# The second half of a first load moves to ScalarE's DMA queue

**Profile.** One profiled execution on the slowest core, in us unless ns is written; L12 is line 12 of the kernel. 1 busy time (PEld: TensorE's weight loads), 2 busy tenths in 40 slices (PEclk: granted clock), 3 DMA queues, 4 the chain that ended last, 5 costly groups with the idle time before them and its releaser, 6 DMA issues.

```text
span 45.2 us, 887 instructions; the slowest of 8 cores (44.4 to 45.2 us)
## 1 busy us (share of the span) xinstructions
PE 40.1 (89%) x330; PEld 18.0 (40%) x330; DVE 27.2 (60%) x79; ACT 33.7 (75%) x32; POOL 17.4 (38%) x28
## 2 busy tenths in 40 slices
PE   3999579994999999999999999998999999899710
PEld 3999356552561212232220316427122224186300
DVE  0035977499869999549899867800920550199430
ACT  2810044569799999999999999999999999930400
POOL 3993450299999499900000029890000000000000
PEclk9999999999999999999999999999999999999999
DMA  0392368000000000000000000000000000000042
GB/s 0 95 188 71 36 212 198 19 0 0 0 0 0 0 15 0 0 0 0 0 7 0 0 0 0 0 0 0 0 15 0 0 0 0 0 0 0 0 171 61
DMA packets 1011, 1.23 MB, mean 27 GB/s; under 512 B 112, under 2 KB 880, under 8 KB 1008
## 3 DMA queue, kind: packets, MB, share of 16 engines
q1 hardware_dynamic: 1008, 1.19, 10.9%
HBM read 0.93 MB, written 0.26 MB: 26 GB/s over the span
## 4 chain that ended last, share of the span: by engine, by line
ACT 43%; PE 28%; DVE 10%; DMA 7%; issue 5%; POOL 2%; SPq 1%; DVEq 0%
ACT probs L385 39%; PE bank L469 13%; DMA cols_z_sb<-cols_z 7%; PE bank L454 4%; PE bank L535 3%; PE bank L532 2%; ACT probs L377 2%; DVE msa_T L765 2%; DVE o_T L652 2%; POOL rstd L321 2%; PE bank L422 2%; ACT gate L389 2%; PE bank L527 1%; PE bank L482 1%; DVE bn L674 1%
## 5 line engine op out<-in xcount | busy, mean ns | idle before, releaser
L385 ACT ACTIVATE probs<-bank 128x1536 f32<-128x1536 f32 (+2 forms) x20 | 25.8, 1418 | 0.3 <-PE bank L454 0.3
L469 PE MATMUL bank<-probs,v_sb 128*32 128x512 f32 (+1 forms) x128 | 16.0, 577 | 0.0
L454 PE MATMUL bank<-q_st,k_st 32*128 32x512 f16 (+1 forms) x60 | 7.6, 370 | 0.1
L454 PEld LDWEIGHTS bank<-q_st,k_st 32*128 32x128 f16 x60 | 2.0, 90 | 13.3 <-ACT probs L385 11.8
L652 DVE STREAM_TRANSPOSE o_T<-bank 128x512 f32<-128x512 f32 (+2 forms) x5 | 3.0, 601 | 6.9 <-PE bank L469 6.9
L517 PE MATMUL bank<-const-float32-0.0 128*128 128x128 f32 x22 | 4.7, 397 | 0.8 <-PEq L859 0.8
L517 PEld LDWEIGHTS bank<-const-float32-0.0 128*128 128x128 f32 x22 | 4.5, 311 | 0.7 <-issue 0.7
L349 POOL TENSOR_TENSOR k_act<-k_relu 128x512 f32<-128x512 f32 x1 | 1.0, 1039 | 7.7 <-DVE k_relu L748 7.7
L469 PEld LDWEIGHTS bank<-probs,v_sb 128*32 128x32 f32 x128 | 2.6, 108 | 3.4 <-issue 3.1
L367 ACT ACTIVATE zn_T<-bank,cols_z_sb 128x128 f32<-128x128 f32 x2 | 0.9, 458 | 3.3 <-PE bank L527 3.3
L674 DVE BATCH_NORM_STATS2 bn<-cols_z_sb 128x6 f32<-128x128 f32 x4 | 1.0, 285 | 3.6 <-DMA cols_z_sb<-cols_z 3.6
(11 more groups left out here) (83 smaller groups left out, 54.9 us busy)
## 6 DMA issues: line engine op xcount, KB each, us to landing
w_sb<-w_rest SPq DMA_DIRECT2D x1, 384.0 KB, 3.2
out<-y_sb SPq DMA_DIRECT2D x1, 192.0 KB, 1.9
cols_z_sb<-cols_z SPq DMA_DIRECT2D x1, 136.0 KB, 2.3
cols_z_sb<-cols_z SPq DMA_DIRECT2D x1, 128.0 KB, 3.3
w_pair_sb<-w_first SPq DMA_DIRECT2D x1, 128.0 KB, 3.3
row_sb<-rows SPq DMA_DIRECT2D x1, 128.0 KB, 3.7
out<-y_sb SPq DMA_DIRECT2D x1, 64.0 KB, 1.7
```

What stands on the lines that cost most here:

```text
L385: nc.scalar.activation(probs[:, at:at + n, wide], bank[:, first:first + n, wide], ACT.Exp, scale=EXP_SCALE, bias=-SHIFT).then_inc(s_probs, 1)
L454: mm = nc.tensor.matmul(bank[:, first + i, wide], k_st[own, g, tile(kt)], q_st[own, g, wide], start=True, stop=True)
L469: mm = nc.tensor.matmul(bank[CW * j:CW * (j + 1), at, wide], v_sb[:, kt, GH * g + j, :], probs[:, slot(GH * u + j), wide], start=kt == 0, ...
```

**Starting point.**

| | us |
|---|---|
| median of 3 runs (46.48 to 48.46) | 46.99 |
| the profiled execution, its own time | 46.99 |
| its span, slowest core (3) | 45.2 |
| spans of cores 0 to 7 | 44.9, 44.9, 44.5, 45.2, 44.4, 45.1, 44.5, 44.5 |
| busy on core 3: TensorE, ScalarE, VectorE, GpSimd | 40.1, 33.7, 27.2, 17.4 |
| first-half load of z: issue to landing | 2.3 |
| second-half load of z: issue to landing | 3.3 |
| first pair's weights: issue to landing | 3.3 |

**Task.**

```python
xn  = layernorm(z)
zn  = layernorm(xn) * ln_w + ln_b
q, k, v = heads(zn @ W_qkv + b_qkv)
attn = softmax(q @ k.T / sqrt(8)) @ v
attn_out = xn + attn @ W_proj + b_proj
x_prev = xn shifted by one token
xr, xk = mu * xn + (1 - mu) * x_prev        # mu_r, mu_k
ffn = sigmoid(xr @ W_r.T) * (relu(xk @ W_k.T) ** 2 @ W_v.T)
out = z + attn_out + ffn
```

**Change tried.** SyncE no longer issues the load of z's second half. After the first half's DMA it runs a nop that raises a semaphore, then issues the first pair's weights. ScalarE waits for that semaphore and issues the second half itself, ahead of its first operation. Sizes and destinations are the same, and SyncE still holds the other weights until the second half has landed.

```diff
+TO_HALF = C_ALL + HTILES * D
...
+        s_z0_issued = sem("z_half0_issued")
...
         @block.sync
         def _(sp):
-            to_half = C_ALL + HTILES * D
-            sp.dma_start(cols_z_sb[:, 0:to_half], cols_z[:, 0:to_half]).then_inc(s_z[0], 16)
-            sp.dma_start(cols_z_sb[:, to_half:], cols_z[:, to_half:]).then_inc(s_z[1], 16)
+            sp.dma_start(cols_z_sb[:, 0:TO_HALF], cols_z[:, 0:TO_HALF]).then_inc(s_z[0], 16)
+            sp.nop().then_inc(s_z0_issued, 1)
             sp.dma_start(w_pair_sb[:, :, :].rearrange("p x d -> p (x d)"), w_first).then_inc(s_w_pair, 16)
             sp.wait_ge(s_z[1], 16)
             sp.dma_start(w_sb[:, :, :], w_rest).then_inc(s_w, 16)
...
         @block.scalar
         def _(act):
             skips_exact = act.mark_branch_hint_location()
+            act.wait_ge(s_z0_issued, 1)
+            act.dma_start(cols_z_sb[:, TO_HALF:], cols_z[:, TO_HALF:]).then_inc(s_z[1], 16)
             act.wait_ge(s_z[0], 16)
             nc.scalar.activation(b_q[:, :], col_sb[:, C_BQ:C_BQ + 1 + NG], ACT.Copy, scale=GROW).then_inc(s_bias, 1)
```

**Effect.** Change in run time: +5.4%.

The changed kernel took 49.11 us (median of 6 runs, 49.03 to 49.63) against 46.94 us (6 runs, 46.48 to 48.46): ratio 1.054, 95% interval 1.043 to 1.066. It is slower by 2.2 us. The profiled execution took 49.15 us with a span of 47.3 us on its slowest core.

The account below looks back on a forecast made before the run. The first nine microseconds were taken as bound by z's arrival; 0.74 us at best, less some 0.3 for sharing, less the chance that a straggler stays, gave about -0.2 us: 46.8 us, range 46.1 to 47.6.

Parts of the forecast that it names:

- the chain through the second half of z: On the slowest core, issue at 1.15 us to first Exp at 9.77; its lateness costs 0.74 us against core 4.
- a late landing goes through to the end: ScalarE works almost without a gap after the first Exp, so a late start lengthens the span: 45.2 against 44.4 us.
- the second half would be issued at about the same time: Its issue was at 1.15 us; SyncE's signal can come no earlier than 1.11 us.
- the table load of ScalarE: Begins after ScalarE's issue, near 1.6 us, takes 1.28 us and ends near 2.9, about when needed.
- the effect of the sharing: Three transfers share DMA engines from the start: second half late less often, worth 0.3 to 0.7 us; first half 0.1 to 0.4 later.
- issuing the weights 0.42 us sooner: First pair's weights issued on SyncE near 1.2 us, not 1.63; used only from 7.36, so worth nothing.
- the sum: Net on the slowest core: 0.74 us at best, less some 0.3 for sharing and a straggler's chance, about -0.2 us.
- The slower outcome that the prediction allowed for: First half lands 0.7 us later on all cores, a straggler stays on one: 48.0 us; slower by over 2% had 0.12.

**Why the prediction was wrong.**

The forecast was 46.8 us, no change; the kernel took 49.11 us against 46.94. The main cause: z's second half lost its place ahead of 128 KB of weights that nobody needs yet. In the kernel before, all loads went through one queue, in the order first half, second half, weights. The change put the second half on ScalarE's queue and let SyncE issue the weights at the same time (1.19 and 1.22 us), so both were in flight together and landed together (at about 5.0 and 5.2 us on core 4, against 3.4 and 5.1 before), and the second half landed at 4.80 us in the median core instead of 3.44. Three runs show that this is the cause. With the weights held back until the second half had landed, still on two queues, the kernel took 47.33 us, against 47.08 for the kernel before beside it. With the queues' roles swapped, both halves of z on SyncE's queue and the weights on ScalarE's, it took 48.94 us. With everything on one queue but the weights ahead of the second half it took 49.25 us, as slow as the changed kernel's 49.11. So what costs is the lost order; a cost of the second queue by itself does not show in these runs. The Trainium skill (DMA: Bandwidth & Descriptors, "Queues, rings and completion order") says that each DMA engine takes turns between the queues that have work for it, a packet at a time; the run with swapped roles agrees, as z kept its order on its own queue there and lost all the same, at 48.94 us.

About half of the loss is not the wait itself but TensorE's clock. On the four slow cores TensorE had finished its warm-up on zeros at 4.7 to 5.4 us and sat idle for 1.2 to 2.1 us, 1.22 us on the slowest; after it had begun again, the granted clock was 0.50 from 8.4 us on, and the products before the first Exp took 3.75 us (0.84 + 0.85 + 0.85 + 1.21) and not 2.28 us (0.67 + 0.43 + 0.43 + 0.75). With three more warm-up matmuls the landing was as late, the products ran at full speed on all eight cores of the profiled execution, and the kernel took 48.01 us: by these medians 1.1 us of the 2.2 belong to the clock (49.11 - 48.01), 1.1 us to the landing (48.01 - 46.94). Two cores of the run with the weights ahead on one queue say the same: z came at the same time to both (5.20 and 5.19 us), the clock fell on one of them only, and that one had a span of 46.9 us against 45.9.

Point by point:

- That the chain through the second half of z sets the slowest core, and that a late landing goes through to the end, was right. The cores with the latest landings, 5.04 to 5.50 us, are the four slowest, at 46.9 to 47.3 us.
- That the second half would be issued at about the same time was right (1.15 and 1.19 us), and so was the table load of ScalarE, which ended at 1.61 + 1.28 = 2.89 us, about when the first half landed (its statistics began at 2.88 to 3.34 us).
- The step that failed is the effect of the sharing. The prediction saw that three transfers would now be in flight from the start, and expected from it that z's second half would be late less often, worth 0.3 to 0.7 us. The sharing was seen, but its loser was named wrong. The first half was expected 0.1 to 0.4 us later on every core; its statistics began at 2.88 to 3.34 us, against 2.90 to 3.30 before. It was ahead of the rest and stayed there. The second half paid, with 1.36 us in the median core.
- That issuing the weights 0.42 us sooner is worth nothing was right as a gain and wrong as a whole: a load that is not needed until 7.4 us came to stand beside one that everything waits for.
- The clock was missing from the sum, which charged a late landing its own length and no more. In the profiled execution of the kernel before that held: the slowest core had clock 1.00 although TensorE sat idle for 0.76 us ahead of its first transpose. In the changed kernel's slowest core a landing 0.58 us later than there put off the first Exp by 1.96 us.
- The slower outcome that the prediction allowed for (48.0 us, by a first half 0.7 us late) had the wrong transfer and too little time, as it too left the clock out.

What stays open: why the second half is late now and then without any weights beside it. With the weights held back on two queues it was late on three cores of the profiled execution (4.46 to 4.73 us), with the weights held back on one queue on one core (4.62 us), and in the kernel before on three (4.20 to 4.47 us). Nor do the runs tell whether one or two queues are better once the weights are late: 48.29 us on one queue has only four executions that scatter by 2.3 us. The change also issued the weights 0.42 us sooner; no run has them on the other queue at their old time, so how much of the loss that would have saved is not known. Nor is it known why the clock fell on some late cores and not on others with the same idle time.

**What to carry to other kernels.**

In these runs one queue acted as a priority list: the load that the chain waits for stood ahead of those that can wait, for as long as they shared its queue. Before a load goes to another engine's queue, or a weight load moves up, ask what will then be in flight beside the critical one, and compare its landing on every core, not only on the slowest. Where TensorE is kept warm up to the arrival of data, a later arrival can be paid twice, so the number of warm-up matmuls belongs to the landing time and changes with it.

**What the hardware showed that was not expected.**

The granted clock in the records can miss a slow stretch. Core 3 of the changed kernel is listed with clock 1.000, but its products are slow too, up to twice as long, after 1.51 us of idle time (ns, least, median and most):

```profile
L535 PE MATMUL bank<-zn_T,w_pair_sb x4: 379/506/763, 8.4 to 10.3; 128*128 128x256 f32 x4
```

In core 1, whose warm-up was followed by only 0.25 us of idle time, the same four took 379 ns in the median and 454 ns at most. With the roles of the queues swapped, three cores with clock 1.000 had spans of 46.8 and 46.9 us in the same way. That the clock had fallen there is read from the length of the matmuls, which is the surer sign.

The same idle time does not always cost clock. With the weights ahead on one queue TensorE sat idle for 1.20 us on core 2 and 1.19 us on core 4; the granted clock fell to 0.50 on the first and stayed full on the second, and their first Exps are 1.00 us apart. With the weights held back, an idle time of 0.99 us was followed by such a fall on one core.

Moving a transfer of 128 KB from third to second place, on one queue, made the next one of the same size late on all eight cores (4.80 to 5.22 us) and the kernel 2.2 us slower (49.25 against 47.05 us), more than the 0.48 us by which its issue came later.
